# A decoder on eight cores: gathers spaced by block or group, an index computed earlier, a convolution with its operands swapped

## The chip, the cores and the metric

The kernel runs on eight NeuronCores of one Trainium2 chip, four on each of two dies. Each core has its own engines: TensorE (PE; PEld is its weight load), VectorE (DVE), ScalarE (ACT), GpSimd (POOL), SyncE (SP, which here only issues DMAs) and 16 DMA engines. The metric is the device time of the slowest core. TensorE's clock has two levels, 2.4 GHz (1.0 in the profile) and 1.2 GHz (0.5).

## The reference

Input is x, 32 batches of 128 rows of 128 numbers (float32), with a context of 120 rows of 96. Four decoder layers follow, each of an attention, a cross-attention and a feed-forward part; the result has the shape of x. The parts that the change touches compute:

```
y[b,:,d] = causal convolution of x[b,:,d] with a kernel K[d,:], for each d     (L0 xattn, S4D)
idx = argmax(softmax(router(x)));  out = expert[idx](x) * its probability       (L0 ffn, L1 ffn: 8 experts)
expert[e](x) = gelu(x @ w1[e] + b1[e]) @ w2[e] + b2[e]      (128 -> 512 -> 128)
wkv: a recurrence over t with per-channel decay, on k, v = mix(x, x one step back) @ Wk, Wv   (L1 attn)
out[s,i,:] = sum over batches j <= i of softmax(q_i . k_j) v_j, at each position s             (L2 attn)
```

## The kernel before, in words

Every core holds the residual stream `X` in SBUF as [T=128 partitions, B=32, D=128]. Up to the L2 attention each core computes all 32 batches, because that attention mixes batches; from then on it keeps its own four. No core sends data to another. The stages run in order, each in a block of its own that ends in a barrier of all engines; inside a block each engine has its own instruction stream, and semaphores order them. The next stage's weights are loaded by SP in the block before (`load_following`).

**`s4d_convolve`** (L3314 to L3345). For each of 128 channels d, one product of the 128x128 Toeplitz matrix of d (stationary) with the 32 batches' column `Yd[:, d, :]` (moving, 32 columns). 16 channels fill a PSUM bank; DVE copies each bank into `Y` (L3343). Four banks rotate.

**`sorted_experts`** (L1836 on; stages L0ffn and L1ffn). Tokens are sorted by expert into 39 blocks of 128 rows, one expert to a block. The sorted place of each row comes from a chain of small DVE operations and products, ending in `source` (L2258), the row index of each block slot. The rows are stored to DRAM (`rows`), with their probability as one more column, and POOL fetches each block by an indirect DMA, `gather(k)` (L1954), one per block. The first LEAD = 16 gathers are issued at once; gather k + 16 waits for the statistics of block k (`stats_ready`). After each four blocks POOL takes a power for the variances (`deviations`, L1959). TensorE's order for block k is `turn_block(k+2)` (transpose, L2038), `up(k+1)` (8 records, L2047), `down(k)` (bias L2054 and products L2057). ScalarE turns the results into `hT`. DVE adds each block up (`z`, L2262), copies the weights of block k+3 (L2132), takes statistics (L2267) and moments, and normalizes with a lag of seven blocks. SP stores finished blocks in fours (`L0ffn_finished`, L1930) to DRAM; the next stage fetches them back.

**`fetch_rows` and `wait_rows`** (L138, L147). The stages after an expert stage fetch `X` back with 32 indirect DMAs, one per batch (L144), counted per group of four batches.

**`wkv_mix`** (L2363 to L2382; L1 attn). POOL fetches all 32 batches first, then for each of eight groups takes the power of the variance, the shift, and so on. TensorE per group: transposes (L2392), six projections (L2403, L2404), output (L2412); DVE runs the scans (L2498) and most of the arithmetic.

**`batch_axis_attention`** (L1400 to L1417; stage L2self). POOL fetches 12 batches, waits for the query, and then per group of four: waits for the group's keys and values, multiplies two score products, fetches the group three ahead.

Of the kernel before, what the change touches and what calls it, by code (L numbers as in the profile page):

```python
# [16 lines left out]
ALU = mybir.AluOpType  # L17
ACT = mybir.ActivationFunctionType
AX = mybir.AxisListType.X

B, T, D = 32, 128, 128
# [8 lines left out]
BLOCKS = B + E - 1  # L30
# [5 lines left out]
def at(eng, sem, n, each=1):  # L36

    eng.wait_ge(sem, (n + 1) * each)
# [1308 lines left out]
def batch_axis_attention(core):  # L1347
# [4 lines left out]
    s = Scope(nc, "L2self")  # L1352
    H, Dh = 16, D // 16
    GR = 4
# [7 lines left out]
    for a, c in enumerate("qkv"):  # L1362
# [24 lines left out]
    step, weights_ready, turned, xT_ready, kv_psum, kv_ready, q_psum, shifted, exps, o_ready, oT_psum, oT_ready, y_psum, var_eps, rstd, done, q_ready, dve_product, pool_product, summed = [  # L1387
        s.sem(n) for n in ("step weights_ready turned xT_ready kv_psum kv_ready q_psum shifted exps o_ready oT_psum "
                           "oT_ready y_psum var_eps rstd done q_ready dve_product pool_product summed").split()]
# [10 lines left out]
    with nc.Block() as block:  # L1400
        @block.sync
        def _(sp):
            core.load_following(sp)

        @block.gpsimd
        def _(pool):
            core.fetch_rows(pool, range(3 * GR))
            pool.wait_ge(q_ready, 1)
            for g in range(B // GR):
                pool.wait_ge(kv_ready, g + 1)  # L1410
                for j in BY_POOL:
                    if g:

                        pool.wait_ge(summed, OWN * (g - 1) + j + 1)
                    pool.tensor_tensor(score_products[j][:], heads(kv[:, g * GR:(g + 1) * GR, 0:D]), query(j, GR), ALU.mult).then_inc(pool_product, 1)
                core.fetch_rows(pool, range((g + 3) * GR, min(B, (g + 4) * GR)))
            for i, j in enumerate(BY_POOL):  # L1417
                pool.wait_ge(exps, i + 1)
                pool.tensor_tensor(value_products[i + 1][:], values, weights(j), ALU.mult).then_inc(pool_product, 1)
            pool.wait_ge(var_eps, 1)  # L1420
            pool.tensor_tensor(rs[:], ve[:], core.neghalf[:, 0:OWN], ALU.pow).then_inc(rstd, 1)
# [401 lines left out]
def sorted_experts(core, name, side):  # L1823
# [7 lines left out]
    s = Scope(nc, name)  # L1831
    GR = 4
    GROUPS = B // GR
    NG = 4
    NGROUPS = -(-BLOCKS // NG)
    LEAD = 16  # L1836
    XS = 16
    XL = 3
    WL = 3
# [37 lines left out]
    incl, start, at_ = s.sb("incl", [T, E, B]), s.sb("start", [T, E, B]), s.sb("at", [T, E, B])  # L1877
    ends, begins, shift = s.sb("ends", [T, E]), s.sb("begins", [T, E]), s.sb("shift", [T, E])
    pos, blk, lane = s.sb("pos", [T, B]), s.sb("blk", [T, B]), s.sb("lane", [T, B])
# [9 lines left out]
    found, source = s.sb("found", [128, BLOCKS]), s.sb("source", [128, BLOCKS], U32)  # L1889
# [10 lines left out]
    logits, sums = s.psum("logits", [T, 512]), s.psum("sums", [T, 512])  # L1900
# [5 lines left out]
    R = type("Ready", (), {n: s.sem(n) for n in names.split()})  # L1906
# [6 lines left out]
    with nc.Block() as block:  # L1913
# [19 lines left out]
        def _(pool):  # L1933
# [29 lines left out]
            pool.wait_ge(R.source_ready, 1)  # L1963
            for k in range(LEAD):
                gather(k)
            for g in range(NGROUPS):
                for k in norm_group(g):
                    if k + LEAD < BLOCKS:

# [148 lines left out]
        def _(dve):  # L2118
            links = [0]

            def link(ins):

                links[0] += 1
                ins.then_inc(R.step, 1)
                dve.wait_ge(R.step, links[0])
# [109 lines left out]
            link(dve.tensor_scalar(marked[:, :, 0, :], in_block[:], rows_from_one[:, 0:1], None, ALU.mult))  # L2235
            for b in range(B):
                dve.tensor_scalar(in_lane[:, b, :], lanes_b[:], lane[:, b:b + 1], None, ALU.is_equal).then_inc(R.in_lane_ready, 1)
            dve.tensor_copy(core.place[:], pos[:]).then_inc(R.step, 1)
            links[0] += 1

            link(dve.tensor_tensor(past[:], numbers[:], ends[:].unsqueeze(1).to_broadcast([128, BLOCKS, E]), ALU.is_ge))
            link(dve.tensor_reduce(owner[:], past[:], AX.X, ALU.add))
# [9 lines left out]
            dve.wait_ge(R.offsets_ready, 1)  # L2252
            for k in range(WL):
                expert_weights(k)
            dve.wait_ge(R.index_psum, 1)
            link(dve.tensor_scalar(found[:], sums[:, 0:BLOCKS], float(B), -float(B), ALU.mult, ALU.add))
            link(dve.tensor_tensor(found[:], found[:], sums[:, BLOCKS:2 * BLOCKS], ALU.add))
            dve.tensor_scalar(source[:], found[:], 0.0, None, ALU.max).then_inc(R.source_ready, 1)  # L2258

            def add_up(k):  # L2260
                dve.wait_ge(R.y_psum, k + 1)
# [55 lines left out]
def wkv_mix(core):  # L2317
# [5 lines left out]
    s = Scope(nc, "wkv")  # L2323
    GR = 4
# [20 lines left out]
    xT, k, v, sr = s.lanes("xT", [D, GR, T + 1]), s.lanes("k", [D, GT]), s.lanes("v", [D, GT]), s.lanes("sr", [D, GT])  # L2345
    pp, sums = s.lanes("pp", [D, GR, T + 1]), s.lanes("sums", [D, 2, GT + 1])
# [11 lines left out]
    S_ = type("Ready", (), {n: s.sem(n) for n in names.split()})  # L2358
# [4 lines left out]
    with nc.Block() as block:  # L2363
        @block.sync
        def _(sp):
            core.load_following(sp)

        @block.gpsimd
        def _(pool):
            for lane in range(2):  # L2370
                pool.memset(xT[lane][:, :, 0:1], 0.0).then_inc(S_.starts_set, 1)
                pool.memset(pp[lane][:, :, 0:1], START).then_inc(S_.starts_set, 1)
                pool.memset(sums[lane][:, :, 0:1], 0.0).then_inc(S_.starts_set, 1)
            core.fetch_rows(pool, range(B))
            for g in range(GROUPS):

                at(pool, S_.var_eps, g)
                pool.tensor_tensor(rs[:, g, :], ve[:, g, :], core.neghalf[:, 0:GR], ALU.pow).then_inc(S_.rstd, 1)
                at(pool, S_.rstd, g)
                pool.tensor_tensor(shift[:, g, :].unsqueeze(2), mv[:, g, :, 0:1], rs[:, g, :].unsqueeze(2), ALU.mult).then_inc(S_.mean_scaled, 1)  # L2380
                at(pool, S_.mean_scaled, g)
                pool.tensor_scalar(shift[:, g, :], shift[:, g, :], -1.0, None, ALU.mult).then_inc(S_.shift_ready, 1)  # L2382

        @block.tensor
        def _(pe):
# [502 lines left out]
def topk_film(core):  # L2888
# [52 lines left out]
    CHUNKS = 8  # L2941
    CH = D // CHUNKS
    SETUPS = 5
# [370 lines left out]
def s4d_convolve(core, Y, toeplitz, given):  # L3314

    nc = core.nc
    s = Scope(nc, "conv")
    CH = 512 // B
    LANES4 = 4
    ps = [s.psum(f"ps{k}", [T, CH, B]) for k in range(LANES4)]  # L3320
    y_psum, y_stored = s.sem("y_psum"), s.sem("y_stored")
    Yd = Y[:].rearrange("t b d -> t d b")
    with nc.Block() as block:
        @block.sync
        def _(sp):
            given.load(sp)
            core.load_following(sp)

        @block.tensor
        def _(pe):  # L3330
            for c in range(D // CH):
                if c >= LANES4:

                    pe.wait_ge(y_stored, c - LANES4 + 1)
                for k in range(c * CH, (c + 1) * CH):
                    last = pe.matmul(ps[c % LANES4][:, k % CH, :], toeplitz[:, k, :], Yd[:, k, :], start=True, stop=True)  # L3336
                last.then_inc(y_psum, 1)

        @block.vector
        def _(dve):  # L3340
            for c in range(D // CH):
                dve.wait_ge(y_psum, c + 1)
                dve.tensor_copy(Yd[:, c * CH:(c + 1) * CH, :], ps[c % LANES4][:]).then_inc(y_stored, 1)  # L3343
            dve.wait_ge(y_stored, D // CH)
    s.close()  # L3345


# [320 lines left out]
```

## Time and profile before

| what | value |
|---|---|
| runs | 2299.93, 2303.53, 2328.94 us; median 2303.53 |
| profiled execution | 2301.59 us, span of its slowest core (core 5) 2299.9 |
| spans, cores 0 to 7 | 2250.5, 2243.3, 2256.4, 2240.0, 2287.3, 2299.9, 2260.3, 2271.8 us |
| PE / DVE / ACT / POOL busy | 67%, 60%, 32%, 35% of the span |
| convolution | 642.9 to 698.7 us |
| L0ffn, from its first gather to its last block | 889.4 to 990 us |
| wkv_mix, first to last scan | 1014.2 to 1147.6 us |
| L1ffn, from its first gather to its last block | 1618.1 to 1722 us |
| L2self, from its first fetch | 1729.5 us on |

The stages follow one another, so a share of busy time over the whole span says little: a stage's time is read from its own stretch. A row of a timeline gives the start, the duration, the engine and line, what is written and read, and how long the engine stood idle before it and what ended that. "Remote" as a releaser is the profile's word for a signal that it can't trace to an instruction of this core.

### The profile page before, as it was taken

Reading aid. Unit: us, or ns where it says so; the run is one execution under the profiler, and the core shown is the slowest. Engines: PE = TensorE matmul, PEld = TensorE weight load, DVE = VectorE, ACT = ScalarE, POOL = GpSimd, SP = SyncE. Lnnn points to the kernel's source line nnn. Section 1 sums busy time; section 2 is a strip of 40 time slices with the busy share of each in tenths; the row PEclk is TensorE's granted clock in tenths of the full one; section 3 lists DMA queues with packets and bytes.
Section 4 is the critical chain, followed back from the end, with each engine's and each line's share of the span. In section 5 each row is a group of like instructions: output and inputs, shape, how many; then the busy total and the mean of one; then the engine's idle time right before and its main releaser. Section 6 shows DMA issues by size and latency. Waiting matters only on the chain. (4 is left out here: it accounts for less than half of the span.)

```text
span 2299.9 us, 34920 instructions; the slowest of 8 cores (2240.0 to 2299.9 us)
## 1 busy us (share of the span) xinstructions
PE 1541.1 (67%) x11980; PEld 1214.5 (53%) x11980; DVE 1370.7 (60%) x4717; ACT 729.1 (32%) x1895; POOL 808.3 (35%) x1117
## 2 busy tenths in 40 slices
PE   5989947777695763935538788774593125767668
PEld 4777734554484553922226666654592114646446
DVE  2577779999914644738963444446384964343342
ACT  2445533333303311623223333233370004322342
POOL 1699836666614423550121111111447510020200
PEclk9999956555657655977656777765795557878779
DMA  3000022200030044320002000009531001002000
GB/s 77 2 2 2 5 53 55 54 6 6 3 104 1 0 34 29 49 68 4 0 8 91 5 5 5 6 2 74 75 66 53 5 8 55 30 20 91 1 1 6
DMA packets 90240, 66.65 MB, mean 29 GB/s; under 512 B 28088, under 2 KB 84016, under 8 KB 89808
## 3 DMA queue, kind: packets, MB, share of 16 engines
q1 hardware_dynamic: 82016, 51.63, 12.4%
q0 software_dynamic: 5168, 11.91, 2.8%
q8 instruction: 98, 1.61, 0.3%
q10 hardware_dynamic: 2880, 0.86, 0.2%
q14 instruction: 78, 0.64, 0.1%
HBM read 52.55 MB, written 11.83 MB: 28 GB/s over the span
## 5 line engine op out<-in xcount | busy, mean ns | idle before, releaser
L439 POOL TENSOR_TENSOR L1x_ss<-L1x_ss,neghalf 128x2 f32<-128x2 f32 x32 | 22.6, 706 | 244.1 <-DVE L1x_ss L803 244.1
L3128 DVE MATCH_REPLACE8 topk_W<-topk_m,topk_W 128x120 f32<-128x120 f32 x384 | 98.4, 268 | 0.0
L1266 DVE TENSOR_REDUCE L0self_mpad<-L0self_bank 128x8 f32<-128x1024 f32 x64 | 75.4, 1219 | 30.4 <-PE L0self_bank L1095 30.4
L486 PE MATMUL L1x_bank<-L1x_q,L1x_k 32*120 32x128 f32 x1024 | 84.0, 313 | 0.0
L3125 DVE MAX8 topk_m<-topk_W 128x8 f32<-128x120 f32 x384 | 79.8, 271 | 0.0
L852 DVE COPY L1x_k<-L1x_bank 128x480 f32<-128x480 f32 x32 | 21.0, 657 | 98.0 <-PE L1x_bank L577 98.0
L1203 ACT ACTIVATE L0self_PT<-L0self_bank 128x1024 f32<-128x1024 f32 x64 | 65.5, 1024 | 42.7 <-PE L0self_bank L1110 42.7
L486 PEld LDWEIGHTS L1x_bank<-L1x_q,L1x_k 32*120 32x120 f32 x1024 | 70.5, 207 | 11.9 <-issue 7.6
L1110 PE MATMUL L0self_bank<-L0self_mT,L0self_sel 32*128 32x128 f32 x1024 | 75.9, 287 | 0.8 <-DVE L0self_mT L1281 0.4
L1110 PEld LDWEIGHTS L0self_bank<-L0self_mT,L0self_sel 32*128 32x128 f32 x1024 | 63.5, 190 | 14.2 <-DVE L0self_mT L1281 6.5
L3057 PE MATMUL topk_bank<-topk_wf,topk_cT 128*128 128x512 f32 x64 | 62.6, 1079 | 11.7 <-ACT topk_cT L3093 11.7
L682 ACT ACTIVATE L1x_oT<-L1x_bank 128x128 f32<-128x128 f32 x32 | 8.9, 278 | 184.5 <-PE L1x_bank L514 184.5
L666 ACT ACTIVATE L1x_PT<-L1x_bank 120x1024 f32<-120x1024 f32 x64 | 62.2, 1024 | 8.2 <-PE L1x_bank L486 8.2
L3050 PE MATMUL topk_bank<-topk_diag,topk_P 128*120 128x128 f32 x256 | 60.4, 410 | 5.4 <-POOL topk_diag L2988 5.4
L1954 POOL DMA_INDIRECT L0ffn_xb<-L0ffn_rows,L0ffn_source x39 | 38.2, 979 | 72.4 <-DVE L0ffn_source L2258 46.1
L1954 POOL DMA_INDIRECT L1ffn_xb<-L1ffn_rows,L1ffn_source x39 | 37.9, 971 | 73.1 <-DMA L1ffn_rows<-L1ffn_prob 42.8
L2412 PE MATMUL wkv_out_ps<-wkv_Wo,wkv_y 128*128 128x128 f32 x64 | 16.4, 438 | 69.9 <-DVE wkv_r L2542 65.2
L3081 ACT ACTIVATE topk_ex<-topk_S,topk_nmx 128x120 f32<-128x120 f32 x128 | 40.0, 382 | 61.2 <-DVE topk_nmx L3130 61.2
L3050 PEld LDWEIGHTS topk_bank<-topk_diag,topk_P 128*120 128x120 f32 x256 | 51.2, 291 | 11.8 <-POOL topk_diag L2988 6.7
L3336 PE MATMUL conv_ps<-Y,toeplitz 128*128 128x32 f32 x256 | 54.8, 401 | 1.5 <-PEq L64 1.5
L2993 POOL TENSOR_TENSOR topk_film<-topk_film,topk_bf 128x256 f32<-128x256 f32 x32 | 23.2, 725 | 92.3 <-ACT topk_film L3087 92.3
L3336 PEld LDWEIGHTS conv_ps<-Y,toeplitz 128*128 128x128 f32 x256 | 54.7, 333 | 1.7 <-issue 1.7
(839 smaller groups left out, 4953.5 us busy)
## 6 DMA issues: line engine op xcount, KB each, us to landing
toeplitz<-s4d_kernel SPq DMA_DIRECT2D x8, 1024.0 KB, 8.0
L2experts_table<-in_L_experts SPq DMA_DIRECT2D x8, 514.5 KB, 9.5
L3experts_table<-in_L_experts SPq DMA_DIRECT2D x8, 514.5 KB, 8.7
L0ffn_W<-in_L_experts_w SPq DMA_DIRECT2D x1, 4096.0 KB
L1ffn_W<-in_L_experts_w SPq DMA_DIRECT2D x1, 4096.0 KB
L0ffn_finished<-L0ffn_z SPq DMA_DIRECT2D x9, 256.0 KB
L1ffn_finished<-L1ffn_z SPq DMA_DIRECT2D x9, 256.0 KB
L0ffn_rows<-X SPq DMA_DIRECT2D x1, 2048.0 KB, 30.1
```

The lines of the kernel that those rows point to most:

```text
L486: last = pe.matmul(scores[0:K, j, c * T:(c + 1) * T], k4[rows, c, :], q4[rows, c, :], start=True, stop=True)
L666: act.activation(PTs[p][:, own], scores[0:K, own].rearrange("k j (c t) -> k j c t", t=T), ACT.Exp, scale=scale).then_inc(pT_ready[half], 1)
L1110: last = pe.matmul(scores[:, j, c * T:(c + 1) * T], sel[rows(j), c, :], mT[half][rows(j), :], start=False, stop=True, skip_group_check=True)
L1203: act.activation(PTs[n % 2][:, own], scores[:, own, :].rearrange("k j (c t) -> k j c t", t=T), ACT.Exp, scale=-scale).then_inc(P_ready[hal ...
L1266: dve.tensor_reduce(mpad[half][:, own, 0:4], scores[:, own, :].rearrange("t j (c k) -> t j c k", k=T), AX.X, ALU.max).then_inc(max_ready[h ...
L1954: pool.indirect_dma_start(xb[:, k, :], None, rows, bass.IndirectOffsetOnAxis(ap=source[:, k:k + 1], axis=0)).then_inc(x_in[k % XS], 16)
L3050: last = pe.matmul(aT_ps, P[:, h, :], diag[:, h, :], start=h == 0, stop=h == H - 1)
L3057: pe.matmul(film_ps, cT[:], wf[:], start=True, stop=True).then_inc(R.film_psum, 1)
L3081: act.activation(ex[:, h, :], S[:, h, :], ACT.Exp, bias=nmx[:, h:h + 1], scale=scale).then_inc(R.exp_ready, 1)
L3125: dve.max(m8[:, q, h, :], src[:, h, :]).then_inc(R.sorted_, 1)
L3128: dve.match_replace(W[:, h, :], m8[:, q, h, :], src[:, h, :], TAKEN).then_inc(R.taken, 1)
L3336: last = pe.matmul(ps[c % LANES4][:, k % CH, :], toeplitz[:, k, :], Yd[:, k, :], start=True, stop=True)
```

## The change

1. `s4d_convolve`: the 32 columns of `Y` become the stationary operand, in one of four column tiles (channel i of a chunk in tile i % 4), and the Toeplitz matrix the moving one. The result has the batches on partitions, so ScalarE copies a chunk out (8 copies) and TensorE transposes it back (4 per chunk, 32 in all) before DVE copies it to `Y`. Products of chunk c stand ahead of the transposes of chunk c - 1.
2. `sorted_experts`, both stages: LEAD 16 becomes 4. On DVE, `found` and `source` are computed ahead of the block owners, bounds and the first three weight copies; the copy of `place` goes behind those.
3. `wkv_mix`: POOL fetches 8 batches first, groups 2 and 3 as the transposes of groups 0 and 1 are done, and group g + 4 after the shift of group g. SP waits for the first group's rows before it loads the following weights.
4. `batch_axis_attention`: 8 batches first, then group g + 2 ahead of the wait for group g's keys (before: group g + 3 behind its products). The same wait on SP.

```diff
 batch_axis_attention
+            core.wait_rows(sp, 0)
             core.load_following(sp)
-            core.fetch_rows(pool, range(3 * GR))
+            core.fetch_rows(pool, range(2 * GR))
             pool.wait_ge(q_ready, 1)
             for g in range(B // GR):
+                core.fetch_rows(pool, range((g + 2) * GR, min(B, (g + 3) * GR)))
                 pool.wait_ge(kv_ready, g + 1)
...
-                core.fetch_rows(pool, range((g + 3) * GR, min(B, (g + 4) * GR)))
 sorted_experts
-    LEAD = 16
+    LEAD = 4
...
-            dve.tensor_copy(core.place[:], pos[:]).then_inc(R.step, 1)
-            links[0] += 1
+            dve.wait_ge(R.index_psum, 1)
+            link(dve.tensor_scalar(found[:], sums[:, 0:BLOCKS], float(B), -float(B), ALU.mult, ALU.add))
+            link(dve.tensor_tensor(found[:], found[:], sums[:, BLOCKS:2 * BLOCKS], ALU.add))
+            dve.tensor_scalar(source[:], found[:], 0.0, None, ALU.max).then_inc(R.source_ready, 1)
...
             for k in range(WL):
                 expert_weights(k)
-            dve.wait_ge(R.index_psum, 1)
...
+            dve.tensor_copy(core.place[:], pos[:]).then_inc(R.step, 1)
 wkv_mix
+            core.wait_rows(sp, 0)
             core.load_following(sp)
-            core.fetch_rows(pool, range(B))
+            core.fetch_rows(pool, range(2 * GR))
+            if core.pending is not None:
+                for g in (2, 3):
+                    pool.wait_ge(S_.x_psum, g - 1)
+                    core.fetch_rows(pool, range(g * GR, (g + 1) * GR))
             for g in range(GROUPS):
...
+                core.fetch_rows(pool, range((g + 4) * GR, min(B, (g + 5) * GR)))
 s4d_convolve
-                for k in range(c * CH, (c + 1) * CH):
-                    last = pe.matmul(ps[c % LANES4][:, k % CH, :], toeplitz[:, k, :], Yd[:, k, :], start=True, stop=True)
+                for i in range(CH):
+                    d = c * CH + i
+                    last = pe.matmul(ps[c % BUF][i % 4 * B:(i % 4 + 1) * B, i // 4, :], Yd[:, d, :], toeplitz[:, d, :], start=True, stop=True)
...
+            def turn(c):
+                pe.wait_ge(y_read, c + 1)
...
+                for i in range(CH // 4):
+                    last = pe.transpose(turned_ps[c % BUF][:, i].rearrange("t j b -> t (j b)"), by_batch[c % 2][:, i, :], core.ident[:])
...
+            for c in range(CHUNKS + 1):
+                if c < CHUNKS:
+                    convolve(c)
+                if c:
+                    turn(c - 1)
...
+                act.activation(by_batch[c % 2][:], ps[c % BUF][:], ACT.Copy).then_inc(y_read, 1)
...
+                dve.tensor_copy(Yd[:, c * CH:(c + 1) * CH, :], turned_ps[c % BUF][:].rearrange("t i j b -> t (i j) b")).then_inc(y_stored, 1)
```

## Rows read from the trace of the kernel before

**Rows 1.** head of the page: the spans of the cores.
```profile
span 2299.9 us, 34920 instructions; the slowest of 8 cores (2240.0 to 2299.9 us)
```

**Rows 2.** stretches on core 5: PE, PEld, DVE, ACT, POOL busy; clock; DMA share; GB/s.
```profile
643.00:699.00 56.00, 54.68 (x256) 54.54 (x256) 8.16 (x8) 0.00 (x0) 0.00 (x0) 0.50 0.37 107
...
889.00:911.00 22.00, 10.69 (x56) 9.41 (x56) 1.67 (x4) 4.46 (x13) 16.45 (x17) 0.62 0.20 50
...
911.00:990.00 79.00, 73.88 (x646) 73.05 (x646) 58.63 (x187) 50.38 (x183) 34.09 (x31) 0.95 0.29 44
```

**Rows 3.** L592 by stretch (columns PE, PEld, clock, DMA); the last copy.
```profile
1185.00:1240.00 55.00, 5.23 (x96) 3.72 (x96) 0.54 0.34 100
...
697.71 1.01 DVE L3343 COPY Y<-conv_ps 128x512 f32<-128x512 f32 x1 [5.80 <-PE conv_ps L3336]
```

**Rows 4.** timeline of one steady block of L0ffn: start, duration, engine, line.
```profile
955.35 1.47 POOL L1959 TENSOR_TENSOR L0ffn_rs<-L0ffn_ve,neghalf 128x4 f32<-128x4 f32 x1
...
957.37 1.11 PE L2057 MATMUL L0ffn_py<-L0ffn_ws,L0ffn_hT 128*128 128x128 f32 x8
...
959.85 0.28 DVE L2267 BATCH_NORM_STATS2 L0ffn_st<-L0ffn_z 128x6 f32<-128x128 f32 x1
...
960.32 0.27 PE L2038 MATMUL L0ffn_tp<-ident,L0ffn_xb 128*128 128x128 f32 x1
...
960.40 1.00 POOL L1954 DMA_INDIRECT L0ffn_xb<-L0ffn_rows,L0ffn_source  x1 [0.99 <-DVE L0ffn_st L2267]
...
960.43 1.06 PE L2047 MATMUL L0ffn_ph<-L0ffn_xbT,L0ffn_ws 128*128 128x128 f32 x8
...
961.38 1.11 PE L2057 MATMUL L0ffn_py<-L0ffn_ws,L0ffn_hT 128*128 128x128 f32 x8
```

**Rows 5.** timeline of the first two gathers of L0ffn, and the second's transpose.
```profile
889.44 1.24 POOL L1954 DMA_INDIRECT L0ffn_xb<-L0ffn_rows,L0ffn_source  x1 [46.10 <-DVE L0ffn_source L2258]
...
890.95 0.95 POOL L1954 DMA_INDIRECT L0ffn_xb<-L0ffn_rows,L0ffn_source  x1 [0.27 <-issue]
...
893.50 0.47 PE L2038 MATMUL L0ffn_tp<-ident,L0ffn_xb 128*128 128x128 f32 x1 [0.68 <-DMA L0ffn_xb<-L0ffn_rows,L0ffn_source]
```

**Rows 6.** timeline of L1ffn, an `up` at half clock.
```profile
1645.37 1.91 PE L2047 MATMUL L1ffn_ph<-L1ffn_xbT,L1ffn_ws 128*128 128x128 f32 x8
```

**Rows 7.** waits in 889 to 911 and in 996 to 1060: total, times, longest.
```profile
DVE L0ffn_z L2262 <- remote: 16.8, 1, 16.8
...
DVE wkv_pp L2498 <- ACT wkv_k L2447: 40.7, 2, 25.1
```

**Rows 8.** sources L2262, L2038, L2498, core 5, then core 3: duration, first and last start.
```profile
L2262 DVE SCALAR_TENSOR_TENSOR L0ffn_z<-L0ffn_py,L0ffn_xb x39: 339/351/353, 905.3 to 989.9; 128x128 f32<-128x128 f32 x39
...
L2262 DVE SCALAR_TENSOR_TENSOR L1ffn_z<-L1ffn_py,L1ffn_xb x39: 336/351/352, 1642.2 to 1722.2; 128x128 f32<-128x128 f32 x39
...
L2038 PE MATMUL L0ffn_tp<-ident,L0ffn_xb x39: 272/273/473, 892.4 to 984.4; 128*128 128x128 f32 x39
...
L2038 PE MATMUL L1ffn_tp<-ident,L1ffn_xb x39: 272/273/476, 1627.7 to 1716.7; 128*128 128x128 f32 x39
...
L2498 DVE TENSOR_TENSOR_SCAN wkv_pp<-wkv_decays,wkv_k x32: 397/399/427, 1014.2 to 1147.6; 128x128 f32<-128x128 f32 x32
...
L2262 DVE SCALAR_TENSOR_TENSOR L0ffn_z<-L0ffn_py,L0ffn_xb x39: 339/350/352, 897.7 to 973.8; 128x128 f32<-128x128 f32 x39
...
L2038 PE MATMUL L0ffn_tp<-ident,L0ffn_xb x39: 272/273/477, 890.5 to 968.3; 128*128 128x128 f32 x39
...
L2498 DVE TENSOR_TENSOR_SCAN wkv_pp<-wkv_decays,wkv_k x32: 391/398/474, 997.1 to 1108.5; 128x128 f32<-128x128 f32 x32
```

**Rows 9.** timeline ahead of the first gather; then the wait ahead of L1ffn's gathers.
```profile
882.93 0.70 PE L2025 MATMUL L0ffn_sums<-L0ffn_marked,L0ffn_in_lane 128*128 128x78 bf16 x8 [0.60 <-DVE L0ffn_in_lane L2237]
...
888.32 0.18 DVE L2258 TENSOR_SCALAR L0ffn_source<-L0ffn_found 128x39 uint32<-128x39 f32 x1
...
POOL L1ffn_xb L1954 <- DMA L1ffn_rows<-L1ffn_prob: 42.8, 1, 42.8
```

More of the change, by code:

```diff
@@ L2254, in _ @@
                 expert_weights(k)
-            dve.wait_ge(R.index_psum, 1)
-            link(dve.tensor_scalar(found[:], sums[:, 0:BLOCKS], float(B), -float(B), ALU.mult, ALU.add))
-            link(dve.tensor_tensor(found[:], found[:], sums[:, BLOCKS:2 * BLOCKS], ALU.add))
-            dve.tensor_scalar(source[:], found[:], 0.0, None, ALU.max).then_inc(R.source_ready, 1)
+            dve.tensor_copy(core.place[:], pos[:]).then_inc(R.step, 1)
+            links[0] += 1
+            dve.wait_ge(R.step, links[0])
             def add_up(k):
@@ L3317, in s4d_convolve @@
     s = Scope(nc, "conv")
[L3318 to L3321, printed above, removed]
+    CH = 16
+    CHUNKS = D // CH
+    BUF = 4
+    by_batch = s.lanes("by_batch", [128, CH // 4, T])
+    ps = [s.psum(f"ps{k}", [128, CH // 4, T]) for k in range(BUF)]
+    turned_ps = [s.psum(f"turned_ps{k}", [T, CH // 4, 4, B]) for k in range(BUF)]
+    y_psum, y_read, turned, y_stored = s.sem("y_psum"), s.sem("y_read"), s.sem("turned"), s.sem("y_stored")
     Yd = Y[:].rearrange("t b d -> t d b")
@@ L3330, in _, with convolve @@
         def _(pe):
-            for c in range(D // CH):
-                if c >= LANES4:
-                    pe.wait_ge(y_stored, c - LANES4 + 1)
-                for k in range(c * CH, (c + 1) * CH):
-                    last = pe.matmul(ps[c % LANES4][:, k % CH, :], toeplitz[:, k, :], Yd[:, k, :], start=True, stop=True)
-                last.then_inc(y_psum, 1)
+            def convolve(c):
+                if c >= BUF:
+                    pe.wait_ge(y_read, c - BUF + 1)
+                for i in range(CH):
+                    d = c * CH + i
+                    last = pe.matmul(ps[c % BUF][i % 4 * B:(i % 4 + 1) * B, i // 4, :], Yd[:, d, :], toeplitz[:, d, :], start=True, stop=True)
+                last.then_inc(y_psum, 1)
+            def turn(c):
+                pe.wait_ge(y_read, c + 1)
+                if c >= BUF:
+                    pe.wait_ge(y_stored, c - BUF + 1)
+                for i in range(CH // 4):
+                    last = pe.transpose(turned_ps[c % BUF][:, i].rearrange("t j b -> t (j b)"), by_batch[c % 2][:, i, :], core.ident[:])
+                last.then_inc(turned, 1)
+            for c in range(CHUNKS + 1):
[3 more added lines that the diff above has]
+                    turn(c - 1)
+        @block.scalar
+        def _(act):
+            for c in range(CHUNKS):
+                act.wait_ge(y_psum, c + 1)
+                if c >= 2:
+                    act.wait_ge(turned, c - 1)
+                act.activation(by_batch[c % 2][:], ps[c % BUF][:], ACT.Copy).then_inc(y_read, 1)
         @block.vector
         def _(dve):
[L3341 to L3344, printed above, removed]
+            for c in range(CHUNKS):
+                dve.wait_ge(turned, c + 1)
+                dve.tensor_copy(Yd[:, c * CH:(c + 1) * CH, :], turned_ps[c % BUF][:].rearrange("t i j b -> t (i j) b")).then_inc(y_stored, 1)
+            dve.wait_ge(y_stored, CHUNKS)
     s.close()
```

## The prediction

> **What bounds the kernel now.** I read the page's head first [rows 1]: the cores end between 2240.0 and 2299.9 us, none waits for data of another, so the slowest, core 5, is the metric, and a change counts where it lies on that core's own chain of stages. The stages run one after another with a barrier between them, so each edit is priced in its own stage and the prices add. Then the windows of the stages that the change touches [rows 2]. In the convolution TensorE is busy 54.68 of 56 us at a granted clock of 0.50 (the lower of the two levels, 1.2 GHz): TensorE bounds it. In the first expert stage the row of 911 to 990 shows TensorE busy 73.88 of 79 us at 0.95, so there it is TensorE at nearly the upper level; the row before it, 889 to 911, has POOL busy 16.45 of 22 us with 17 instructions, the gathers issued in one go, and TensorE half idle. The timeline of one steady block [rows 4] shows what a block needs: 2.0 us between one `down` product and the next (957.37, 961.38 is two blocks on). The profiled execution took 2301.59 us, its span 2299.9; the median of the runs is 2303.53. Two per cent, about what a measurement of this kernel can tell from no change, is 46 us: 2257 to 2350.
>
> **The convolution.** Before, 128 products with the Toeplitz matrix as the stationary operand and 32 columns moving make 256 records in 54.68 us, 214 ns each. After, the 32 columns are stationary in one of four column tiles and the 128x128 matrix moves. The nearest form is L592, 120*32 stationary with 120x128 moving, in groups of four column tiles: 96 records in 5.23 us at 0.54, 54.5 ns each [rows 3]. 256 x 54.5 = 14.0 us. Added are 32 transposes of 128x128, no row shows them in this setting: from one every 0.21 us (the spacing of the convolution's own records) to twice that, 6.8 to 13.7; I take 7, as two records of 128x128 in a row are the nearer case. Behind the last product comes a tail: one copy on ScalarE, four transposes, one copy on DVE, each near the 1.01 us copy [rows 3]: 3.2. The ScalarE copies of the earlier chunks lie beside products; without that cover they would cost 8 x about 1. What no row shows is the change between column-tiled products and full transposes, 16 times. From below it is nothing, from above a drain of two such spacings each, 0.43, 6.8 in all; I take 0.15 each, 2.4, as L592 shares its stretch with full-array products without losing its rate. Sum 26.6, with 1.5 for starting 28, against 54.68 + 1.0 = 55.7: **-28**, bounds -18 to -34. The Trainium skill ("TensorEngine Tiling (Array Packing)", Key Properties) says that changing the tiling mode drains TensorE, which speaks against interleaving products and transposes; by that rule the upper bound above would be nearer, and the gain 4 smaller.
>
> **The expert stages, the gathers' lead 16 to 4.** This is the large term. TensorE's order per block k is turn(k+2), up(k+1), down(k). Gather k+4 waits for the statistics of block k. So a loop closes: statistics(k), gather(k+4), turn(k+4), which stands in iteration k+2 ahead of down(k+2), then statistics(k+2). It covers two blocks. Its pieces [rows 4]: down starts 957.37 and lasts 1.11, so it ends at 958.48; that block's statistics (after its result and a weight copy on DVE) are at 959.85 and last 0.28, so 958.48 to 960.13 = 1.65; the gather is issued at 960.40, 0.27 later. From a transpose, 960.32, to the end of the down behind it, 961.38 + 1.11 = 962.49, is 2.17. Between them lies a gather: issued at 890.95, used at 893.50, 2.55 us [rows 5]; the first took 2.9 (889.44 to 892.4, [rows 5, 8]). Loop: 1.65 + 0.27 + 2.55 to 2.9 + 2.17 = 6.64 to 6.99 us for two blocks, **3.4 us a block** where TensorE needs 2.0. With a lead of 16 the loop covered 14 blocks and was hidden. Three things lengthen it. The power that POOL does after every fourth block (1.47 us, [rows 4]) stands before the next gather: 0 to 0.37 a block, I take 0.1. The store of 256 KB after every fourth block shares the DMA engines with the gathers, on which the loop now waits; no row prices it, so 0 (it is hidden from a single gather) to as much as the gather's own 2.55 once in four blocks, 0.6; I take 0.15. And TensorE now stands still for 2.8 of each 6.8 us: in the row 889 to 911, where it waited between blocks, the clock was 0.62 instead of 0.95 [rows 2]. At the lower level an `up` takes 1.91 [rows 6] instead of 1.06 [rows 4]; the 2.17 become 3.9 and the loop 8.5, 4.3 a block. A fifth of the blocks in that state adds 0.2. So 3.86 a block, from 3.35 to 4.35.
>
> Blocks 0 to 3 are gathered at once, the other 35 are paced: from the first result to the last 3 x 2.4 + 35 x 3.86 = 142 us. Before, it is 905.3 to 989.9 = 84.6 in the first stage, 1642.2 to 1722.2 = 80.0 in the second [rows 8]. So +57.4 and +62.
>
> **The burst's stall goes.** While 16 gathers stand in POOL, core 5 shows a wait of 16.8 us of the first result, put down to "remote" [rows 7]; core 3 has none. First transpose to first result is 892.4 to 905.3 = 12.9 on core 5, 890.5 to 897.7 = 7.2 on core 3 [rows 8]: a shorter burst returns 5.7. In the second stage 1627.7 to 1642.2 = 14.5, less 7.2 gives 7.3. With these the stages cost **+52** and **+55**.
>
> **Index ahead of the copies.** `found` needs the sums, complete at 882.93 + 0.70; `source` is started at 888.32, behind three weight copies [rows 9]. Moved ahead it could come some 4 us earlier: **-4** in the first stage (bounds 0 and -4.5: the copies then end 0.6 later, hidden by the gather's 2.9). In the second stage the gathers wait 42.8 us for the stored probabilities [rows 9]: nothing.
>
> **wkv_mix.** 32 gathers in one burst become 8, then four per group. DVE's second scan waited 25.1 us on core 5 [rows 7]; from first scan to last it takes 133.4 us on core 5 and 111.4 on core 3 [rows 8], 22 apart. With short bursts I expect core 5 to run as core 3: **-22**, bounds 0 and -25. The new cost: group g+4 is fetched only when group g's variance is there. A group takes 111.4 / 7 = 16 us on DVE, four gathers 4 x 1.2 + 2.9 = 8, so TensorE's transposes of that group come later than now but before DVE asks for the keys; a few us if not. POOL's own power and shift stand ahead of the fetch, as the code has it. SP's wait for the first rows delays only loads for a later stage and keeps them off the first gathers: 0 to -3, counted 0.
>
> **L2self.** POOL issues the same 32 gathers and 16 products in the same order but for the fetch that moves ahead of one wait: 0, bounds -2 and +5 (the loads of the next stage start some us later, long before it needs them).
>
> **Sum**: 2301.6 - 28 + 52 + 55 - 4 - 22 = 2354.6; I say **2355** (2357 against the median). Each 0.1 us of a block is 7 us of the result. Core 3, which has no stall to win back and the shortest span, comes to 2240 - 28 - 4 + (142 - 76.1) x 2 = 2340, so the dies would come within 15 us.
>
> **Rivals.**
> - *The loop at its shortest*: full clock, nothing in its way, 3.4 a block, 32 us less: 2323, within 2%. For it: a gap of 2.8 us is short. Against: the 0.62. The Trainium skill ("DMA: Bandwidth & Descriptors", Anatomy of one DMA) gives a gather from POOL about 2.0 us of fixed cost; by that figure the loop would be 6.1, the time about 2298 as an estimate; the trace's 2.55 to 2.9 is longer and is what I use. Chance 0.27.
> - *The half clock throughout*: 4.3 a block: 2385. For it: the convolution's own row, where even a busy TensorE stands at 0.50. Chance 0.15.
> - *The stall is not the burst's*: eight gathers in a row still hold signals up, or the cause lies elsewhere; 22 + 13 us stay: 2390. With the shortest loop it is 2358. Chance 0.10.
> - *The other side, the lead is long enough*: gathers hidden, all stages as on core 3. Then 2301.6 - 28 - 4 - 22 - 5.7 - 8 (core 3's pace) - 7.3 - 4 = 2223, faster by 3.4%. It decides below 2.5 us a block (2257 = 2223 + 2 x 35 x 0.5), a loop of 5.0 us; but 1.92 + 2.17 are spent without the gather, and the 0.9 left is less than POOL's 1.00 for issuing one [rows 4]. Chance 0.07.
> - *The forecast's own case*: 0.41.
>
> Within 2% falls most of the shortest loop and a part of the forecast's case below 2350 (under 3.8 a block): 0.37. Faster 0.07; slower 0.56. The range of 8 in 10 runs from 2300 (the shortest loop with the convolution, wkv and the store at their best, 23 less) to 2398 (half clock, with the convolution's low end).
>
> **What would show it.** In the new trace POOL's gathers should wait for DVE `st` 35 times a stage and `tp` on TensorE for DMA as often, 2 to 3 us in every second block; results spaced 3.4 to 4.3 us apart; clock in the stage between 0.6 and 0.95. No "remote" waits near 900 and 1020. Convolution 28 us, with ScalarE 8 copies. It would be wrong if results of the expert stages still come every 2.0 us, if wkv's first-to-last scan stays at 133, or if the convolution exceeds 38.

## The result and the profile after

The changed kernel takes 2364.62 us (median of 4 runs, 2354.3 to 2368.86), the kernel before in the same comparison 2301.73. The ratio is 1.0273, with a 95% interval of 1.0227 to 1.0319: slower, by 63 us. The forecast was 2355, in a range of 2300 to 2398, with 0.56 for slower. (Times given below are medians over all runs of a kernel, while the ratios leave out the runs in which one die took longer at a lower clock than the other, which matters most for LEAD 6, where two of five runs remain, and for wkv's fetches alone, where six of eleven remain, with a median of 2273.3.)

The slowest core of the profiled execution is now core 0, and the dies end together, which answers [rows 1]; the head of the page after:

```profile
span 2360.7 us, 35009 instructions; the slowest of 8 cores (2342.5 to 2360.7 us)
```

The same stretches as in [rows 2], on core 0 of the kernel after: PE, PEld, DVE, ACT and POOL busy, then clock, DMA share and GB/s.

```profile
645.30:663.00 17.70, 15.49 (x294) 13.06 (x293) 8.28 (x8) 6.15 (x8) 0.60 (x1) 0.93 0.70 79
...
858.00:1002.00 144.00, 90.62 (x669) 83.56 (x667) 62.31 (x191) 51.84 (x183) 44.45 (x44) 0.93 0.14 30
1022.00:1134.00 112.00, 60.36 (x164) 32.79 (x163) 107.39 (x166) 35.80 (x53) 37.15 (x37) 0.73 0.07 17
1629.00:1781.00 152.00, 96.96 (x664) 91.72 (x663) 62.12 (x191) 57.98 (x183) 44.19 (x44) 0.87 0.17 43
```

The convolution takes 17.6 us from its first product to its last copy in the mean of the cores, instead of 55.8, most of it at the upper clock. In the two expert stages TensorE does the same work (90.62 and 96.96 us) in 144 and 152 us: it is idle for more than a third. Why, the waits of L0ffn say (total, times, longest):

```profile
POOL L0ffn_xb L1955 <- DVE L0ffn_st L2269: 93.6, 35, 6.9
DVE L0ffn_z L2264 <- PE L0ffn_py L2058: 71.6, 35, 7.0
ACT L0ffn_xbT L2099 <- PE L0ffn_tp L2039: 64.0, 37, 5.5
PEld L0ffn_tp L2039 <- DMA L0ffn_xb<-L0ffn_rows,L0ffn_source: 60.1, 32, 5.4
```

Read as a ring: the gathers wait for the statistics 35 times, the transposes for the gathers, VectorE for the products. The transposes wait in nearly every block, 1.9 us each time, where the forecast had 2 to 3 us in every second one. The timeline shows one turn of it (start, duration, engine, line; in brackets the idle time before and what ended it):

```profile
920.19 0.28 DVE L2269 BATCH_NORM_STATS2 L0ffn_st<-L0ffn_z 128x6 f32<-128x128 f32 x1
...
920.74 1.00 POOL L1955 DMA_INDIRECT L0ffn_xb<-L0ffn_rows,L0ffn_source  x1 [2.16 <-DVE L0ffn_st L2269]
...
923.85 0.33 PE L2039 MATMUL L0ffn_tp<-ident,L0ffn_xb 128*128 128x128 f32 x1 [1.41 <-DMA L0ffn_xb<-L0ffn_rows,L0ffn_source]
...
924.98 1.11 PE L2058 MATMUL L0ffn_py<-L0ffn_ws,L0ffn_hT 128*128 128x128 f32 x8
...
927.46 0.29 DVE L2269 BATCH_NORM_STATS2 L0ffn_st<-L0ffn_z 128x6 f32<-128x128 f32 x1
...
928.02 0.95 POOL L1955 DMA_INDIRECT L0ffn_xb<-L0ffn_rows,L0ffn_source  x1 [2.66 <-DVE L0ffn_st L2269]
```

From 920.74 to 928.02 is 7.28 us for two blocks. The gather takes 3.11 of it (920.74 to 923.85), transpose to end of `down` 2.24, end of `down` to next gather 1.93: the forecast's pieces, with a gather somewhat longer. This is one of the quicker turns. In the mean of the eight cores the three pieces are 3.34, 2.61 and 1.98 us in L0ffn and 3.60, 2.73 and 1.97 in L1ffn; with its three additions the forecast had 3.0, 2.57 and 2.12.

Cut at the first and last starts of the same lines, the slowest cores compare as follows. "Segment" runs from one such start to the next; the last two columns are means over the eight cores, in which one core's chance counts less. The router product is TensorE's first product for the router's logits (L2006 before).

| segment | before, core 5 | after, core 0 | difference | before, mean | after, mean |
|---|---|---|---|---|---|
| up to the convolution | 642.9 | 645.2 | +2.3 | 639.5 | 638.4 |
| convolution and FiLM, to L0ffn's first router product | 201.5 | 161.1 | -40.4 | 202.8 | 162.5 |
| to L0ffn's first gather | 45.0 | 40.9 | -4.1 | 45.0 | 41.3 |
| first gather to last result, L0ffn | 100.5 | 154.4 | +53.9 | 94.9 | 157.6 |
| to the first scan of wkv | 24.3 | 20.4 | -3.9 | 25.5 | 20.6 |
| first to last scan | 133.4 | 111.1 | -22.3 | 120.1 | 111.3 |
| to L1ffn's first gather (L1x in it) | 470.5 | 477.2 | +6.7 | 463.0 | 471.5 |
| first gather to last result, L1ffn | 104.1 | 170.0 | +65.9 | 97.9 | 170.2 |
| the rest | 577.7 | 580.4 | +2.7 | 575.2 | 579.1 |

The differences sum to 60.8, the difference of the spans.

### The profile page after: what moved, and what is told of

It is laid out like the page before. It is cut to its first block and busy times, and to the rows that moved or that the text cites. A ratio compares the mean times of both kernels' runs of the same rounds, so it can differ in the third digit from the quotient of the medians.

```text
span 2360.7 us, 35009 instructions; the slowest of 8 cores (2342.5 to 2360.7 us)
## 1 busy us (share of the span) xinstructions
PE 1518.7 (64%) x12012; PEld 1187.1 (50%) x12012; DVE 1377.8 (58%) x4717; ACT 739.1 (31%) x1903; POOL 811.4 (34%) x1117
## 5 line engine op out<-in xcount | busy, mean ns | idle before, releaser
L2264 DVE SCALAR_TENSOR_TENSOR L1ffn_z<-L1ffn_py,L1ffn_xb 128x128 f32<-128x128 f32 x39 | 13.7, 351 | 103.7 <-PE L1ffn_py L2058 103.5
L2039 PE MATMUL L1ffn_tp<-ident,L1ffn_xb 128*128 128x128 f32 x39 | 13.8, 355 | 79.0 <-DMA L1ffn_xb<-L1ffn_rows,L1ffn_source 79.0
L2264 DVE SCALAR_TENSOR_TENSOR L0ffn_z<-L0ffn_py,L0ffn_xb 128x128 f32<-128x128 f32 x39 | 13.7, 350 | 71.7 <-PE L0ffn_py L2058 71.6
```

Source lines behind the costliest of these rows:

```text
L2264: dve.scalar_tensor_tensor(out=z[:, k, :], in0=py[k % 2][:, 0:D], scalar=xb[:, k, XO + D:RW], in1=xb[:, k, XO:XO + D], op0=ALU.mult, op1=A ...
```

## The experiments

**The convolution alone.** The kernel before with the new `s4d_convolve`:

```
 before.py:  s4d_convolve(...)  replaced by that of the change; nothing else
```

> The kernel before with the convolution of the change alone. Theory: the two traces give the convolution 201.5 against 161.1 us from its first product to the first transpose of L0ffn, 40 us, of which the upper clock in the stretch is the part I had not foreseen (products every 39 ns instead of 54); that gain is the stage's own and nothing later takes it back: 2301 - 40 = 2261 (2255 to 2268). Rival A: the clock in the stretch was an accident of the profiled run or comes from another edit, then the gain is the forecast's 28: 2273. Rival B: the die with the stalls (cores 4 to 7) stalls longer when it arrives earlier: 2280 and more.

Measured: 2248.97 us, ratio 0.9799 (0.9731 to 0.9867): faster, below the expected range, and whether by 2% is not settled. The segment from the convolution to L0ffn is 162.4 us in the mean of the cores against 202.8: the 40 us are the edit's own, and the rival with 28 falls. The wide interval does not fix the last ten of the 52 us by which the medians differ (from the kernel before's profile to this one, the cores' mean span fell by 41). No theory had foreseen that the stalls are on the other die, cores 0 to 3. The clock shows where the gain beyond the forecast comes from. Before, in steps of 5 us on core 5:

```profile
645.00:650.00 5.00, 5.00 (x25) 5.00 (x25) 0.07 (x1) 0.00 (x0) 0.00 (x0) 0.50 0.47 87
650.00:655.00 5.00, 5.00 (x25) 5.00 (x25) 0.95 (x1) 0.00 (x0) 0.00 (x0) 0.50 0.28 21
655.00:660.00 5.00, 5.00 (x26) 5.00 (x25) 1.02 (x1) 0.00 (x0) 0.00 (x0) 0.50 0.24 62
```

and after, on core 0:

```profile
645.00:650.00 5.00, 4.83 (x100) 4.51 (x100) 1.00 (x1) 1.52 (x2) 0.00 (x0) 0.73 0.63 118
650.00:655.00 5.00, 5.00 (x107) 4.13 (x105) 2.89 (x4) 2.42 (x3) 0.00 (x0) 1.00 0.42 34
```

Both follow a stretch at 0.50 (640 to 645), and both keep TensorE busy with almost no gap. With 32 columns moving over a 128x128 load the clock stays at the lower level for the whole stage; in the new form, 128 columns moving over a load of 32 with transposes between, it has risen to the upper one by 650, 5 us after the first product. Other cores show the same: on core 1 of the changed kernel, where the first product starts at 639.5, the clock is 0.50 in 640 to 645 and 0.97 in 645 to 650. Which part of the new form raises it, the products or the transposes, was not tried.

**LEAD 4 alone.**

```diff
-    LEAD = 16
+    LEAD = 4
```

> The kernel before with LEAD 4 alone in both expert stages. Theory: the loop statistics, gather, transpose, down of two blocks sets the pace, 3.9 us a block in L0ffn and 4.1 in L1ffn whatever else is changed: from first gather to last result 154 instead of 100 and 170 instead of 104 on core 5: 2301 + 54 + 66 = 2421 (2405 to 2430). Rival: the slow L1ffn (4.1) is an effect of the other edits (clock, later loads of L2self), then L1ffn gives +55 and the time is near 2408.

Measured: 2415.16 us, ratio 1.0521 (1.0448 to 1.0594). First to last result is 146.5 us in L0ffn and 153.0 in L1ffn (means of the cores), against 147.2 and 153.6 in the whole change: the pace does not depend on the other edits, the rival falls.

**The whole change with LEAD 16, and with LEAD 8.**

```diff
-    LEAD = 4
+    LEAD = 16      (second kernel: LEAD = 8)
```

> The changed kernel with LEAD back at 16 in both stages, all else changed. Theory: the loop then covers 14 blocks and is hidden, results come every 2.0 us. If the long burst of gathers is what stalls cores 4 to 7, their stages keep the 13 us and the slowest core is near 2365 - 120 = 2245; remote waits of 8 to 28 us come back in L0ffn and L1ffn on cores 4 to 7, none in wkv. Rival: the stalls were not the burst's; then all cores are near 2228 and no remote wait is seen.

> The changed kernel with LEAD 8 in both stages. Theory: the loop now spans six blocks, (1.9 + 3.2 to 5.4 + 2.2) / 6 = 1.2 to 1.6 us a block, under the 2.0 that TensorE needs, so it is hidden, and a burst of 8 gathers is short enough to stall no core: 2365 - 120 - 13 = 2232 (2222 to 2240), all cores alike, faster than LEAD 16 by about 13. Rival: a gather that lands late (5 us behind a store) still reaches TensorE at a lead of 8: some us a stage more, 2245 or above.

Measured: LEAD 16 2227.63 us, ratio 0.974 (0.967 to 0.9809); LEAD 8 2214.43, ratio 0.9645 (0.9586 to 0.9704). Giving back the lead returns 137 us, and 150 with the shorter burst; both are faster than the kernel before, LEAD 8 by 3.5%; the interval of LEAD 16 reaches just past 2%. For LEAD 16 the time is the rival's, 2228, but the waits are the theory's. With LEAD 16 the first and last results of L0ffn on core 1 and then on core 5:

```profile
L2264 DVE SCALAR_TENSOR_TENSOR L0ffn_z<-L0ffn_py,L0ffn_xb x39: 339/351/352, 860.8 to 950.4; 128x128 f32<-128x128 f32 x39
```

```profile
L2264 DVE SCALAR_TENSOR_TENSOR L0ffn_z<-L0ffn_py,L0ffn_xb x39: 318/350/353, 846.2 to 922.9; 128x128 f32<-128x128 f32 x39
```

89.6 us on core 1, 76.7 on core 5, and likewise on all cores of their dies. The difference is a stall in which ScalarE and VectorE stand still together while the products they wait for, the first two rows, have ended 10 us before (timeline of core 1, LEAD 16):

```profile
861.83 1.51 PE L2058 MATMUL L0ffn_py<-L0ffn_ws,L0ffn_hT 128*128 128x128 f32 x8
...
863.29 1.06 PE L2048 MATMUL L0ffn_ph<-L0ffn_xbT,L0ffn_ws 128*128 128x128 f32 x8
...
869.37 0.94 POOL L1955 DMA_INDIRECT L0ffn_xb<-L0ffn_rows,L0ffn_source  x1 [0.27 <-issue]
...
874.39 1.14 ACT L2113 ACTIVATE L0ffn_hT<-L0ffn_ph,L0ffn_b1c 128x128 f32<-128x128 f32 x4 [11.95 <-remote]
874.49 0.35 DVE L2264 SCALAR_TENSOR_TENSOR L0ffn_z<-L0ffn_py,L0ffn_xb 128x128 f32<-128x128 f32 x1 [11.85 <-remote]
```

The third row is the last of 17 gathers in a row. On all 16 stalled cores of the four kernels traced with LEAD 16 and no pauses, the last of these waits ends between 0.5 us before and 4.5 us after the end of that burst. So the stall belongs to the long burst, as the theory had it, but not to cores 4 to 7: it falls on one die, here 0 to 3. With LEAD 8 no such wait over 4 us is left on any core. But LEAD 8 has its own loss in some cores, which no theory named: on core 0 the blocks came every 2.40 us for some 50 us, with no gap in TensorE's work. Busy times and clock of that stretch on core 0, then core 4:

```profile
850.00:870.00 20.00, 20.00 (x140) 19.81 (x140) 10.57 (x30) 11.01 (x40) 8.68 (x9) 0.75 0.12 28
870.00:890.00 20.00, 20.00 (x152) 19.81 (x151) 14.42 (x44) 11.54 (x41) 10.09 (x10) 0.81 0.23 52
```

```profile
850.00:870.00 20.00, 20.00 (x182) 19.88 (x182) 15.17 (x46) 13.84 (x51) 12.66 (x12) 1.00 0.13 32
```

The same program, 0.75 and 0.81 against 1.00, on a TensorE without a gap in either. In shorter windows the slow stretch is neither of the two levels named at the start: windows of 5 us between 855 and 900 show a steady 0.81, as this one on core 0:

```profile
870.00:875.00 5.00, 5.00 (x40) 4.96 (x39) 3.61 (x12) 2.84 (x10) 3.05 (x3) 0.81 0.13 30
```

From 910 on, core 0 is at 1.00 and its blocks come about every 2.0 us. What holds the clock at 0.81 is open.

**LEAD 5**: 

```diff
-    LEAD = 4
+    LEAD = 5
```

> The changed kernel with LEAD 5. Theory: the loop now spans three blocks; in the changed kernel it took 7.8 us in L0ffn and 8.3 in L1ffn (two blocks of 3.9 and 4.13), so 2.6 and 2.75 us a block: first to last result 7 + 34 x 2.6 = 95 us and 7 + 34 x 2.75 = 101, time 2365 - 50 - 52 = 2263. Rival: the pace is set by how fast POOL or the DMA queue can serve gathers at all, not by the loop's length; then LEAD 5 gives about the same 3.9 a block and 2360.

Measured: 2250.35 us in one run. First to last result 97.9 and 99.5 us (means), against 95 and 101 expected. The law of the loop holds: the pace is the loop's length over LEAD - 2 blocks, and how fast gathers can be served isn't the limit. The time is 13 us under the expected 2263.

**The convolution in groups of two chunks.**

```diff
-            for c in range(CHUNKS + 1):
-                if c < CHUNKS:
-                    convolve(c)
-                if c:
-                    turn(c - 1)
+            for c in range(0, CHUNKS + 2, 2):
+                if c < CHUNKS:
+                    convolve(c)
+                    convolve(c + 1)
+                if c:
+                    turn(c - 2)
+                    turn(c - 1)
```

> The changed kernel with products and transposes of the convolution in groups of two chunks: 8 changes between column-tiled products and full transposes instead of 16. If a change costs 0.15 to 0.43 us, the convolution is 1.2 to 3.4 us shorter from first product to last, less what the longer tail costs (about 1.8, the transposes of one more chunk and its copies). If a change costs nothing that can be seen, it is about 1.8 longer. Time within a few us of 2365 either way.

Measured: 2363.49 us in one run. On TensorE two chunks of 64 product records and 8 transposes take 3.15 us (core 5):

```profile
647.58 2.19 PE L3348 MATMUL conv_ps<-toeplitz,Y 128*32 128x128 f32 x64
649.70 1.10 PE L3357 MATMUL conv_turned_ps<-ident,conv_by_batch 128*128 128x128 f32 x8
650.73 2.16 PE L3348 MATMUL conv_ps<-toeplitz,Y 128*32 128x128 f32 x64
```

In the changed kernel one chunk takes 1.77 us (core 0):

```profile
648.89 1.26 PE L3348 MATMUL conv_ps<-toeplitz,Y 128*32 128x128 f32 x32
650.08 0.66 PE L3357 MATMUL conv_turned_ps<-ident,conv_by_batch 128*128 128x128 f32 x4
650.67 1.24 PE L3348 MATMUL conv_ps<-toeplitz,Y 128*32 128x128 f32 x32
```

1.77 - 3.15 / 2 = 0.195 us a chunk, with one change between tilings less: a change costs about 0.2 us, the forecast had 0.15. To the next stage nothing of it is left (163.4 us in the segment, 162.5 in the changed kernel).

**The order of the products.**

```diff
-                for i in range(CH):
+                for i in [4 * b + a for a in range(4) for b in range(4)]:
```

> The changed kernel with the 16 products of a chunk in another order: four in a row go to the same column tile instead of one to each. Theory: the short products are short because four column tiles work at the same time; in a row on one tile they take 4 x 39 = 156 ns or more each, the convolution 18 + 256 x 0.117 = 48 us, the gain of the swap gone. Rival: it is the swap alone (32 columns to load instead of 128) that saves; then the order changes little and the convolution stays near 18 us. Either way the clock of the stretch shows whether the upper level belongs to this form.

Measured: 2357.84 us in one run, the segment 174.1 us, 11.6 more. (The whole time does not show it: the changed kernel's own runs lie 15 us apart.) Both expectations miss: 32 records take 2.57 us (core 5),

```profile
642.87 2.57 PE L3348 MATMUL conv_ps<-toeplitz,Y 128*32 128x128 f32 x32
```

80 ns each where the tiles alternate every 39. Four column tiles in turn give a factor of 2.05, not 4; and the clock reaches 1.00 here too, so the upper level belongs to the new form and not to the tiles in turn. The 214 ns of before thus come down to 39 by three factors: 2 from the clock, 1.34 from the swap of the operands, 2.05 from the tiles. The first two are an estimate: they take 107 ns, half of 214, for the old form at the upper clock, which no run shows. And the 39 ns hold a share of the change of tiling: where two chunks stand together, 64 products start 2.12 us ahead of the transposes and 32 start 1.19 ahead, so 32 more cost 0.93, or 29 ns each.

**The fetches of wkv alone, without SP's wait.**

```diff
-            core.fetch_rows(pool, range(B))
+            core.fetch_rows(pool, range(2 * GR))
+            if core.pending is not None:
+                for g in (2, 3):
+                    pool.wait_ge(S_.x_psum, g - 1)
+                    core.fetch_rows(pool, range(g * GR, (g + 1) * GR))
...
+                core.fetch_rows(pool, range((g + 4) * GR, min(B, (g + 5) * GR)))
```

> The kernel before with the spaced fetches of wkv_mix alone, without SP's wait for the first rows. Theory: the burst of 32 gathers is what stalls one die there; first to last scan is 111 us on all eight cores instead of 111 to 133, and the gap between the last result of L0ffn and the first scan stays at 23 to 29 us, as the 4 us it lost in the changed kernel belong to SP's wait. Time 2301 - 10 to 22 = 2279 to 2291, the slowest core still held by the stalls of the expert stages. Rival: the gap shortens to 20 too; then the wait is worth nothing. Rival: the stall stays (133 us on one die), then it was not the burst.

Measured: 2278.07 us, ratio 0.9924 (0.988 to 0.9968), so faster by less than 2%. First to last scan is 110.8 to 111.1 us on all eight cores; in the kernel before it is 111 on cores 0 to 3 and 121 to 133 on the others. Core 0 here, then core 4:

```profile
L2503 DVE TENSOR_TENSOR_SCAN wkv_pp<-wkv_decays,wkv_k x32: 396/399/449, 1016.2 to 1127.3; 128x128 f32<-128x128 f32 x32
...
L2503 DVE TENSOR_TENSOR_SCAN wkv_pp<-wkv_decays,wkv_k x32: 398/401/428, 998.9 to 1109.7; 128x128 f32<-128x128 f32 x32
```

In the same execution cores 0 to 3 still stall in L0ffn, whose burst was left long, and nowhere in wkv: the spacing takes the stall away. The gap ahead of the first scan stays at 22.9 to 30.5. It is 25.0 and 24.7 in the mean with the convolution alone and with LEAD 4 alone, 25.5 before, and 20.6 in the whole change, so SP's wait is by exclusion what is worth the other 5 us of the stage, which I had counted as 0. It was not tried by itself.

**The stores at the end of the stage.**

```diff
-                sp.wait_ge(R.normed, k[-1] + 1)
+                sp.wait_ge(R.normed, BLOCKS)
```

> The changed kernel with LEAD 4, but the ten stores of finished blocks of each expert stage all issued behind the last block. In the changed kernel a gather takes 3.24 us from issue to use on average in L0ffn (least 2.54) and 3.52 in L1ffn (least 2.81). Theory: the excess of 0.7 is the stores in the way: without them the mean falls to 2.7 and 2.95, the loop by 0.5 to 0.6, first to last result by 35 x 0.27 = 9 to 10 us a stage (146 to 136), and the stores come back as some 10 us between the last result and the next stage. Rival: the late gathers wait for something else (each other, the other cores' traffic), then the mean stays above 3.1 and the pace at 3.9 and 4.1.

Measured: 2340.11 us in one run. First to last result falls from 147.2 to 134.9 and from 153.6 to 141.2 us (means), 12.3 each, 0.35 us a block; 6.6 come back between L0ffn and the first scan, and 3.5 behind L1ffn. The gather's mean (issue to the start of its transpose, for the 35 paced gathers, all cores) falls from 3.34 to 2.96 us in L0ffn and from 3.60 to 3.20 in L1ffn; on core 0 alone it falls only from 3.24 to 3.18 in L0ffn, and single gathers of 5 us remain. The least is 2.5 and 2.8. So the stores are about half of what a gather takes beyond its least time; the rest is open. The loop of two blocks falls by more than the gather in it, as the way from transpose to end of `down` falls too, by 0.2 us in both stages.

**LEAD 6.**

```diff
-    LEAD = 4
+    LEAD = 6
```

> The changed kernel with LEAD 6. The loop spans four blocks: 7.8 / 4 = 1.95 us a block in L0ffn, 8.3 / 4 = 2.07 in L1ffn, on TensorE's own 2.0 (2.4 where the clock is at 0.81). Theory: some late gathers show, 2 to 6 us a stage over LEAD 8: 2214 + 4 to 12 = 2218 to 2226. Rival: any lead that covers the mean is enough: within 2 us of LEAD 8, as its shorter burst pays for it.

Measured: 2221.8 and 2230.1 us. First to last result 82.1 and 82.0 us against 80.0 and 76.2 with LEAD 8: 2 and 6 us, as expected. Covering the loop's mean is not enough, late gathers show: TensorE stands idle before the 38 later transposes for 5.1 and 7.0 us in all, against 1.1 and 3.4 with LEAD 8 (means).

**LEAD 16 with pauses between the gathers.**

```diff
             for k in range(LEAD):
                 gather(k)
+                pool.tensor_tensor(pause[:, k:k + 1], core.ones[:, 0:1], core.neghalf[:, 0:1], ALU.pow)
```

> The changed kernel with LEAD 16, and a power of one column (0.56 us) on POOL after each of the first 16 gathers of a stage: as many gathers in a row, issued every 1.9 us instead of 1.22. Theory: the stall of one die (first to last result of L0ffn 88 to 90 instead of 76.7, ScalarE and VectorE waiting 8 to 12 us put down to remote) comes from gathers issued back to back; with the pauses it is gone on all cores. Rival: it comes from the number of gathers that stand between two waits of POOL; then it stays, and with the longer burst lasts longer. The other costs: none, 1.9 is under TensorE's 2.0 a block.

Measured: 2226.07 us in one run; inconclusive. The pauses were not free: the power of the first four blocks now stood behind a longer burst, and VectorE waited for it (core 5: total, times, longest):

```profile
DVE L0ffn_z L2283 <- POOL L0ffn_rs L1961: 8.3, 1, 8.3
```

With this wait L0ffn is 87 us from first to last result on cores 4 to 7, where no wait over 4 us is put down to remote. On cores 0 and 1 waits put down to remote of up to 7 us were still there, so slower issue does not remove the stall wholly.

**LEAD 8 with the grouped convolution**, the version for use.

```diff
-    LEAD = 4
+    LEAD = 8        (and the convolution's order as above)
```

> The changed kernel with LEAD 8 and the convolution's products and transposes in groups of two chunks. Theory: LEAD 8's 2214 less 1 of the convolution: 2213 (2205 to 2222), and a ratio to the kernel before of 0.963, clear of no change. Rival: a burst of 8 is at the edge, and in another build one die stalls again; then 2225 to 2235.

Measured: 2213.71 us, ratio 0.9647 (0.9601 to 0.9693). It beats both kernels; beside LEAD 8 alone (0.9645) the grouping gives nothing that can be measured.

## Why the prediction was right, and where it was off

The main step was right. The closed loop of statistics, gather, transpose and `down` over LEAD - 2 blocks sets the pace; LEAD 4 alone, LEAD 5, 6, 8 and 16 show it. The sum came out within 10 us, 2355 against 2365, and that is partly luck: the convolution gave back 12 us more than forecast, the second expert stage cost 11 more, SP's wait gave 4, and segments that were counted as 0 came out 12 longer between these two cores. Term by term:

- **Convolution, -28, bounds -18 to -34.** Measured -40, beyond the far bound, and the stage took 17.6 us where 28 was to be seen. The step of this term that failed is the clock under the prices: products at 54.5 ns were taken from a stretch at 0.54 and transposes at 0.21 us from one at 0.50, but the clock rises with the new form. Eight chunks of 1.77 us make 14.2, against 14.0 + 7 + 2.4 = 23.4. Of the further 3 us the tail is 0.7: it was 2.5 us on core 0, against 3.2. For the change of tiling the Trainium skill's rule ("TensorEngine Tiling (Array Packing)", Key Properties: a mode switch drains TensorE) is in line with a cost of about 0.2 us a change, nearer to the 0.15 taken than to the upper bound of 0.43; that bound was two record spacings at the lower clock.
- **The pace, 3.86 us a block.** Measured (147.2 - 7.2) / 35 = 4.0 in L0ffn and 4.2 in L1ffn. The mis-sized term is the gather with the stores beside it, 2.7 + 0.3 us in the loop, measured as 3.34 and 3.60: the stores were priced at 0.15 a block and cost 0.35. L1ffn's rows also take longer to gather, 2.8 at least against 2.5. The power, 0.1 a block, was hardly felt: the way from `down` to the next gather is 1.98 us with it, 1.92 without. The clock's 0.2 a block was to lengthen the 2.17 from transpose to end of `down`; that is 2.61 and 2.73, or 0.22 and 0.28 a block, of which the clock (0.93 and 0.87) and other waits were not told apart. One price for both stages was an error of some 11 us in the second.
- **The stages, +52 and +55.** Measured +53.9 and +65.9 between the slowest cores. In the first, first to last result grew by 59.5 (forecast 57.4) and the stall gave back 5.6 (5.7); the second, 72.3 and 6.4 against 62 and 7.3, carries the pace's error.
- **The burst's stall.** It goes, as forecast. That it is a thing of cores 4 to 7 was read from one execution. Each trace with a long burst has it on one die only: the kernel before on cores 4 to 7, the five variants on 0 to 3. The build need not be what decides: in all seven later runs of the kernel before that were made beside the first four variants, the slowest core is one of 0 to 3.
- **Index ahead of the copies, -4.** Measured -4.1 (45.0 us in each kernel without this edit, 40.8 to 41.3 in the mean in each with it), and 0 in L1ffn: the gathers still wait for the stored probabilities there (51.5 us).
- **wkv, -22.** Measured -22.3; and a further 4 to 5, by exclusion from SP's wait, priced at 0 with a bound of -3. The late transposes cost no scan time.
- **L2self, 0.** The rest of the kernel, L2self in it, is the same within 3 us.
- **The rivals.** The loop at its shortest was 3.4 us a block; even without the stores it is 3.65 and 3.83, and 4.0 and 4.2 with them. The other side needed 2.5 us a block or less and fell by a wide margin. The stall did not stay. Half clock throughout did not come: 0.87 and 0.93, with TensorE idle for a third of the time.

What stays open: which signal is late in a stall, and why on one die only; what else than stores delays a gather; 6 to 8 us more ahead of L1ffn's first gather in the changed kernel's profiled run (61.0 us from L1ffn's first router product to its first gather in the mean of the cores, 52 to 56 in every other kernel run here); and what holds the clock at 0.81.

## What to carry to other kernels

Draw the ring that a buffer or lead limit closes, with DMA latency in it, and divide its length by the number of tiles that the lead leaves inside it: here (LEAD - 2), since the transpose runs two blocks ahead. A lead has two sides, and both were measured: 4 took 150 us more than 8, 16 let a burst stall a die, 8 hid the gathers and 6 did so but for 2 to 6 us a stage. And price a new form of matmul with both clock levels: the form itself may move the clock.

## What I had not expected of the hardware

- The clock followed the form of the work here and not only how busy TensorE was: 55 us busy without a gap at 0.50 with 32 columns moving, and 1.00 some 5 us into the form with 128 moving over a load of 32 columns.
- Four column tiles in turn gave 39 ns a record against 80 in a row on one tile, a factor of 2.05, changes of tiling included.
- With bursts of 16 to 32 indirect DMAs from POOL, ScalarE and VectorE of one die waited up to 13 and 21 us at a time in L0ffn, which cost L0ffn 13 us with LEAD 16 in the changed kernel and wkv 8 to 23 where its burst was left long; with bursts of 4 to 8 no such wait over 4 us was seen.
- TensorE without a gap ran for some 50 us at a steady 0.81 on one core while another, in the same program, ran at 1.00.
